# An adapter with layernorm: the order of the third part's matmuls, and of ScalarE's and VectorE's work, in the first batch

### What does this kernel compute?

```python
h = jnp.einsum('bsh,bhk->bsk', hidden_states, W_down[role]) + b_down[role][:, None, :]
h = jax.nn.gelu(h, approximate=False)
u = jnp.einsum('bsk,bkh->bsh', h, W_up[role]) + b_up[role][:, None, :]
y = hidden_states + u
mean = jnp.mean(y, axis=-1, keepdims=True)
var = jnp.mean(jnp.square(y - mean), axis=-1, keepdims=True)
yn = (y - mean) * jax.lax.rsqrt(var + LN_EPS)
return yn * gamma[role][:, None, :] + beta[role][:, None, :]
```

### What was edited?

In the first batch's down stage the third part's 24 matmuls (index `NLOAD - 2`) are ordered by passes (all eight high times high, then those with the low half of x, then those with the low half of W_down), with a wait for each operand ahead of its pass; before, they went column block by column block, all three passes together, behind one wait for both low halves. On ScalarE the first gelu goes ahead of the rounding of the next batch's first x part, and the other three go ahead of the rounding of its first W_down part; each of the first batch's variances of tiles 0, 1 and 2 goes ahead of the rounding of the next batch's part 1, 2 and 3. On VectorE the splits follow that order.

```diff
@@ TensorE, steps(b), first batch
                 if first:
-                    pe.wait_ge(x_split, NLOAD - 1)
-                    pe.wait_ge(wd_split, NLOAD - 1)
-                    for kc in range(KC):
+                    for down_pass in range(len(PASSES)):
+                        if down_pass == 0:
+                            pe.wait_ge(x_hi_ready, NLOAD - 1)
+                            pe.wait_ge(wd_hi_ready, NLOAD - 1)
+                        elif down_pass == 1:
+                            pe.wait_ge(x_split, NLOAD - 1)
+                        else:
+                            pe.wait_ge(wd_split, NLOAD - 1)
                         for c in range(CPL):
-                            for down_pass in range(len(PASSES)):
+                            for kc in range(KC):
                                 down(NLOAD - 2, c, kc, down_pass)
@@ ScalarE, first_steps
                 for i in range(KC):
                     round_wu(0, i)
+                gelu(0, 0, role)
                 round_next_x(0, 0)
-                gelu(0, 0, role)
-                round_wd_part(1, 0)
                 for kc in range(1, KC):
                     gelu(0, kc, role)
+                round_wd_part(1, 0)
+                variance(0, 0)
                 round_next_part(0, 1)
-                variance(0, 0)
-                round_next_part(0, 2)
                 variance(0, 1)
                 store(0, 0)
-                round_next_part(0, 3)
+                round_next_part(0, 2)
                 variance(0, 2)
                 store(0, 1)
+                round_next_part(0, 3)
@@ VectorE, first_steps
                 for i in range(KC):
                     split_wu(0, i)
+                split_h(0, 0)
                 split_x_part(1, 0)
-                split_h(0, 0)
-                split_wd_part(1, 0)
                 for kc in range(1, KC):
                     split_h(0, kc)
                 bias_tile(0, 0)
                 bias_tile(0, 1)
+                split_wd_part(1, 0)
                 sum_tile(0, 0)
                 up_steps(0)
```

### What does the profiler show before the change?

The page is one execution under the profiler, slowest core; times in us unless marked ns, Lnnn a source line. Parts: engine busy times, 40 slices in busy tenths (PEclk is TensorE's granted clock), DMA queues, the critical chain, the costliest instruction groups (busy, mean ns, idle before and its releaser), DMA issues.

```text
span 363.2 us, 4953 instructions
## 1 busy us (share of the span) xinstructions
PE 354.1 (97%) x1547; PEld 289.5 (80%) x1547; DVE 285.9 (79%) x300; ACT 183.4 (50%) x299; POOL 59.2 (16%) x73
## 2 busy tenths in 40 slices
PE   9999999999999999999999999999999999999992
PEld 4787778888888888888888888888888888888881
DVE  3688699589893989939997599957989489893886
ACT  5674564762258613684156823567144862255131
POOL 0000133002320032202131021400232003320002
PEclk9999999999999999999999999999999999999998
DMA  6999989981999729995498936998289991745023
GB/s 196 399 408 410 372 251 362 380 326 51 303 360 366 272 88 342 326 374 199 129 382 319 368 131 203 347 371 301 105 271 353 372 328 47 243 144 208 1 115 116
DMA packets 27659, 96.59 MB, mean 266 GB/s; under 512 B 3202, under 2 KB 3714, under 8 KB 27650
## 3 DMA queue, kind: packets, MB, share of 16 engines
q1 hardware_dynamic: 23186, 81.27, 62.9%
q10 hardware_dynamic: 4464, 15.21, 10.8%
HBM read 79.70 MB, written 16.78 MB: 266 GB/s over the span
## 4 chain that ended last, share of the span: by engine, by line
PE 85%; DMA 5%; SPq 4%; DVE 2%; issue 1%; POOL 0%; ACT 0%; DVEq 0%; POOLq 0%
PE up_ps L303 44%; PE down_ps L296 42%; DMA wd_stage<-W_down 5%; SPq L201 1%; SPq L196 1%; SPq L253 1%; SPq L204 1%; SPq L183 0%; SPq L186 0%; POOL rstd L558 0%; SPq L159 0%; DVE h_full L665 0%; DVE wd_lo L597 0%; DMA roles_sb<-roles 0%; DVE rows L632 0%
## 5 line engine op out<-in xcount | busy, mean ns | idle before, releaser
L296 PE MATMUL down_ps<-x_hi,wd_hi 128*128 128x512 f32 x256 | 82.2, 390 | 0.2 <-DVE wd_lo L597 0.2
L296 PE MATMUL down_ps<-x_lo,wd_hi 128*128 128x512 f32 x256 | 82.1, 389 | 0.0
L296 PE MATMUL down_ps<-x_hi,wd_lo 128*128 128x512 f32 x256 | 81.9, 389 | 0.0
L303 PE MATMUL up_ps<-wu_hi,h_hi 128*128 128x512 f32 x256 | 79.6, 390 | 1.2 <-DVE rows L632 1.1
L303 PE MATMUL up_ps<-wu_lo,h_hi 128*128 128x512 f32 x256 | 79.5, 389 | 0.0
L303 PE MATMUL up_ps<-wu_hi,h_lo 128*128 128x512 f32 x256 | 79.4, 389 | 0.0
L556 POOL TENSOR_TENSOR var_eps<-var,eps 128x1 f32<-128x1 f32 x31 | 22.1, 714 | 294.1 <-ACT squares L461 294.1
L458 ACT ACTIVATE neg_mean_scaled<-row_sum 128x1 f32<-128x1 f32 x31 | 6.3, 203 | 122.1 <-DVE rows L632 122.1
L620 DVE TENSOR_TENSOR h_lo<-h_full,h_hi 128x512 fp32r<-128x512 f32 x32 | 22.2, 693 | 44.7 <-ACT h_hi L453 44.7
L303 PEld LDWEIGHTS up_ps<-wu_hi,h_hi 128*128 128x128 f32 x256 | 47.9, 188 | 11.8 <-DVE rows L632 1.5
L296 PEld LDWEIGHTS down_ps<-x_hi,wd_hi 128*128 128x128 f32 x256 | 48.1, 188 | 11.4 <-issue 1.5
(11 more groups left out here) (45 smaller groups left out, 254.6 us busy)
## 6 DMA issues: line engine op xcount, KB each, us to landing
wu_stage<-W_up SPq DMA_DIRECT2D x32, 512.0 KB, 7.0
rows<-x SPq DMA_DIRECT2D x32, 512.0 KB, 7.3
x_stage<-xT SPq DMA_DIRECT2D x30, 512.0 KB, 6.9
wd_stage<-W_down SPq DMA_DIRECT2D x30, 512.0 KB, 8.4
out<-rows ACTq DMA_DIRECT2D x28, 512.0 KB, 3.6
b_up_row<-b_up SPq DMA_DIRECT2D x8, 512.0 KB, 5.0
gamma_row<-gamma SPq DMA_DIRECT2D x8, 512.0 KB, 9.5
beta_row<-beta SPq DMA_DIRECT2D x8, 512.0 KB, 10.3
```

Source lines behind the costliest of these rows:

```text
L296: return pe.matmul(down_ps[:, kc, :], wd_part[:, n, c * K + kc * P:c * K + (kc + 1) * P], x_part[:, n, c * S:(c + 1) * S], start=start, st ...
L303: mm = pe.matmul(up_ps[:, t % 2, half], h_part[:, kc, t * P:(t + 1) * P], wu_part[:, kc, half], start=(kc == 0 and h_part is h_hi and wu_p ...
```

### What were the times without the change?

| | us |
|---|---|
| median of 3 runs | 363.3 |
| the runs | 363.22, 363.3, 364.17 |
| the profiled execution's own time | 365.03 |
| its span | 363.2 |
| PE busy | 354.1 (97%) |
| DVE busy | 285.9 (79%) |
| ACT busy | 183.4 (50%) |
| mean granted TensorE clock | 0.996 of full |

### What was predicted before the run?

The prediction took TensorE to bound the kernel (busy 97% of the span); its terms 0.45 + 0.31 + 1.4 = 2.15 us came off 363.3 us, giving 361.2 us, range 360.7 to 362.3.

### Did it help?

New time over old: 0.9979, so close to no change.

| | before | after |
|---|---|---|
| median, us | 363.54 (22 runs) | 362.82 (22 runs) |
| lowest to highest, us | 362.95 to 364.78 | 362.68 to 363.25 |
| the profiled execution's own time, us | 365.03 | 363.25 |
| its span, us | 363.2 | 361.4 |

The ratio is 0.9979, with a 95% interval of 0.9973 to 0.9985: the change takes 0.55 to 0.98 us off (363.54 x 0.0015 and 363.54 x 0.0027). It is a real gain, but about a third of the 2.15 us that was forecast (363.3 to 361.2). The spread shrinks too, from 1.8 us between lowest and highest to 0.6.

What follows compares the result with a forecast made beforehand.

Steps and rivals of the forecast that it cites:

- TensorE bounds the kernel, and time won in the first batch reaches the end: TensorE busy 97% of the span, no idle from 60 to 340 us; first-batch gains reach the end if helpers keep ahead.
- The three stalls: TensorE's first-batch losses at the third part, the second h_lo and the last up tile; removing them gains 2.15 us.
- the moved roundings: Roundings of parts 2 and 3, moved later, have slack of over a microsecond; nothing is added on TensorE.
- The rival: Part 3's later rounding stalls TensorE over 3 us in the next batch, giving about 364.5 us; chance of slower 0.02.
- 1.4 us: Last up tile, first batch: started 45.94 instead of 44.65, plus 0.11 us run-in; variance ahead removes about 1.4 us.
- The three terms: The first batch's gains at the third part, second h_lo and last up tile: 0.45 + 0.31 + 1.4 = 2.15 us.
- The 0.45 us for the matmuls by passes: Third part's first matmul waited for W_down's low half: 0.37 + 0.08 us, removed as first 8 need only high halves.
- the 0.31 us for the gelus: First tile's up matmuls stalled on the second h_lo: 0.22 + 0.09 us, removed with the gelus ahead.

Runs made afterwards that it cites:

- the kernel before once more: The kernel before, unchanged, run again for a second trace: 363.79 us (12 runs), ratio to before 0.9997 (0.9982 to 1.0012).

### Why was the prediction wrong?

The main cause of the measured gain: in the first batch of the kernel before, the first variance stood on ScalarE behind the rounding of the next batch's second x part, and that rounding waited for its load. The load so fixed when VectorE could finish the first up tile and sum the second, and with that when TensorE could start the last one. With the variances alone moved, and nothing else, the ratio to the kernel before was 0.998 (0.9969 to 0.999), beside 0.9979 (0.9973 to 0.9985) for the whole change; with only the matmuls by passes it was 1.0003 (0.9992 to 1.0015), and with only the gelus moved 1.0007 (0.9997 to 1.0017).

In the profiled execution of the kernel before, the rounding of that x part and the second sum, which frees the last up tile, stand so:

```profile
36.71 1.05 ACT L416 CAST x_hi<-x_stage 128x1024 fp32r<-128x1024 f32 x1 [5.54 <-DMA x_stage<-xT]
...
44.65 1.22 DVE L632 SCALAR_TENSOR_TENSOR rows<-up_ps,rows 128x1024 f32<-128x1024 f32 x1
```

The prediction was a 2.15 us gain, to 361.2 us with a range of 360.7 to 362.3. Measured were 363.54 before and 362.82 after, a gain of 0.55 to 0.98 us by the interval.

- **TensorE bounds the kernel, and time won in the first batch reaches the end.** Right. In four traces (two of the kernel before, one with only the matmuls by passes, one with only the gelus moved) the span ended 317.2 to 317.3 us after the start of the last up tile of batch 0. After the change, PE waited for nothing between 10 and 345 us.
- **The three stalls go, and the moved roundings cost nothing.** Right for the trace of the kernel after: there the third part, the second h_lo and the last up tile all start on time (17.10, 29.34, 44.30), and the second sum ended at 42.69, where 42.6 was forecast. The rival, that the later rounding of part 3 stalls TensorE by 3 us, did not come.
- **Their sizes.** Wrong: this is the step that failed. 0.45, 0.31 and 1.4 us were read from one profiled execution and taken off the median. That execution took 365.03 us, against a median of 363.3 us over the three runs then at hand (363.54 over 22), and its time and that median were both known before the forecast. Its x part was rounded from 36.71 us on; in three other traces with the old order of the variances and the same order of loads this was 36.15, 35.33 and 35.06. The last up tile followed 9.22 to 9.24 us behind, each time. Its loads were late early on: the first batch's third x part was rounded from 13.27 us on, and from 12.70 in a second trace of the same kernel, which is all of the difference between those two at the second x part (36.71 and 36.15). From the median one can work back: 363.54 less 1.84 us (the median difference between a run's time and its span) less 317.25 us puts the start of that tile at 44.45 us in a median execution of before. An unhindered start is at 43.81, as in the trace with the variances alone moved. That leaves an estimated 0.64 us, plus 0.11 of run-in after a stall: 0.75 us in all, where the sum had 2.15 and 0.72 were measured (363.54 - 362.82). The estimate starts from the measured median of before, so it says where the time sat and is no second measurement of the gain.
- **The three terms as separate gains.** Wrong as well. The 0.45 us for the matmuls by passes and the 0.31 us for the gelus brought nothing when each was made alone. The traces show two reasons, and no run separates them. First, while the last wait stands and its end is fixed by a load, time won earlier on TensorE is only waited out: in the second trace of the kernel before, nothing was lost at the third part, and the last stall was still 1.30 us. Second, the two earlier stalls are mostly not there. The third part's row was 0.37 us late in the recorded execution and on time in all four other traces with the old order of its matmuls; the second h_lo's was 0.22 us late in the recorded one, 0.05 in the second trace, and on time in the three others with the old order of the gelus. In the recorded execution the third part's stall came from the same late loads: the low half of W_down was ready at 16.86 us and TensorE came for it at 16.63; in the second trace it was ready at 16.30.
- **Is the landing the cause, or only a companion of a loss elsewhere?** The cause. With the next batch's second W_down part loaded ahead of the second x part, so that x comes later in the queue, the kernel before took 364.56 us beside 363.4 (ratio 1.0025, 1.0012 to 1.0038), and its last up tile still waited for the second sum, 8.95 us behind the rounding of x. The same swap in the changed kernel gave 362.73 (0.9978, 0.9967 to 0.9989 to the same kernel before). The changed order has some 5.8 us of work between that rounding and the end of the second sum (36.91 to 42.69), not 9.2, and 1.6 us to spare.

What the change really buys is independence from the load. In the four traces with the old order of the variances and of the loads, the execution ended as late as its load landed. The times of the kernel before go from 362.95 to 364.78 us over 22 runs, those of the changed kernel from 362.68 to 363.25. That the landing makes all of the wider spread is inferred, as most of these runs have no trace. The recorded execution of before, at 365.03 us, lay beyond even that spread, and the forecast credited the change with the whole distance.

The Trainium skill's page "Perfetto Trace Analysis" (Optimization Strategy) says to find the gaps on the engine that binds and then what each waits for. The trace agrees for the gap that counted: what stood behind it led to the variance, whose move alone brought the gain. The sizes of the gaps in one trace did not hold for the median. The last up tile started 1.29 us late in the first trace, 1.30 in the second, 0.49 with the passes alone and 0.12 with the gelus alone.

What stays open: why the landing differs by up to 1.65 us (35.06 to 36.71) between executions. The 0.56 us between the two traces of the kernel before are there at 13 us already; of the 0.82 us between the second of them and the trace with the passes alone (36.15 and 35.33) only 0.07 are there by then (12.70 and 12.63), so the rest comes later. Open too is whether the passes and the gelus add up to 0.2 us to the variances (362.82 beside 363.0; the intervals overlap).

### What carries over to other kernels?

Before a stall is turned into microseconds, set the profiled execution's own time beside the median. Where it lies well above it (here 365.03 beside 363.54) and a wait for a load stands in the stall's chain, part of the stall may belong to that execution alone; a second trace of the same kernel shows which stalls come back. Of several stalls in a row on the binding engine, those ahead of one whose end is fixed from outside are paid back into it for as long as it stands. Work that needs nothing from a load should not stand behind a wait for one in an engine's order: here that cost 0.7 us in the median and more in the slowest executions, and its removal narrowed the spread of the times from 1.8 to 0.6 us.

### What did the runs show of the hardware that was not expected?

A late start of the loads was not made up in the 23 us that followed. Stretches of the two traces (busy time by engine, granted clock, DMA share, GB/s), first of the kernel before once more:

```profile
8.00:35.00 27.00, 27.00 (x120) 22.14 (x119) 21.64 (x24) 17.45 (x22) 0.00 (x0) 1.00 1.02 398
```

then of the kernel after:

```profile
8.00:35.00 27.00, 27.00 (x120) 22.34 (x119) 20.80 (x22) 17.29 (x22) 0.00 (x0) 1.00 1.02 399
```

The 16 DMA engines are fully busy from 8 to 35 us, at 398 and 399 GB/s. In the profiled execution of the kernel before (also 399 GB/s) the loads were 0.57 us behind those of its second trace at 13 us, and 0.56 us behind at 36 us. The Trainium skill's page "DMA: Bandwidth & Descriptors" (Where 436 GB/s comes from) gives 435 GB/s for the ports and says that for transfers between HBM and SBUF the HBM side, about 358 GB/s, binds; further up (Bandwidth) it gives that figure for two cores of the HBM domain streaming at once. Here one core ran and 398 GB/s were measured over 27 us, so the lower figure did not bind on it.

The first f32 matmuls differ between executions, too. In the kernel after's trace:

```profile
5.56 0.76 PE L296 MATMUL down_ps<-x_hi,wd_hi 128*128 128x512 f32 x1
6.12 0.63 PE L296 MATMUL down_ps<-x_lo,wd_hi 128*128 128x512 f32 x1
...
7.10 0.63 PE L296 MATMUL down_ps<-x_hi,wd_lo 128*128 128x512 f32 x2
```

and in that of the kernel before, the same instructions:

```profile
5.65 0.47 PE L296 MATMUL down_ps<-x_hi,wd_hi 128*128 128x512 f32 x1
5.96 0.40 PE L296 MATMUL down_ps<-x_lo,wd_hi 128*128 128x512 f32 x1
...
6.65 0.62 PE L296 MATMUL down_ps<-x_hi,wd_lo 128*128 128x512 f32 x2
```

The third pair starts 0.45 us later in the first, with a granted clock of 1.00 (2.4 GHz) from 5 to 7 us in both. With the old order such a slow start can hide under the last stall. The trace with only the gelus moved began almost as slowly (that pair at 7.00), and its end still followed its load, at a span of 361.5. The changed kernel has nothing left to wait for, and its profiled execution has a span of 361.4, most of its other runs 360.9 to 361.1. In the two other traces without a wait later on (only the variances moved; the changed kernel with the two loads swapped) that pair started at 6.61 and 6.55, and the span was 360.9 each time. The cause of the slow start was not looked into.
